# A bidirectional state-space layer with a mixture of experts: expert choice out of PSUM, ScalarE's square root, a first front over four PSUM banks

## The chip, the cores and the metric

The kernel runs on one core of a Trainium2 chip. The metric is the device time of one execution in microseconds (us). PE is TensorE, ACT is ScalarE, DVE is VectorE, POOL is GpSimd, SP is SyncE, which here issues all DMAs. PSUM is the accumulator memory in eight banks of 512 fp32 columns, which PE writes and DVE and ACT read and write; SBUF is the main on-chip memory.

## The reference

Two post-normalized layers run on a batch of 4 sequences of 2048 tokens with 256 features. The first is a selective state-space block (Mamba) in both directions; the second has one shared expert and eight routed ones, of which two are chosen per token. All is fp32.

```python
def mamba_block(x, ...):                    # forward, and on the flipped sequence
    xi, z = split(x @ in_W.T)               # 512 channels each
    xc = silu(conv4(xi) + conv_b)           # causal, 4 taps, per channel
    x_dbl = xc @ xproj_W.T                  # 16 for dt, 16 for B, 16 for C
    dt = softplus(x_dbl[:16] @ dt_W.T + dt_b)
    h = exp(dt * A) * h + (dt * xc) * B     # per channel and each of 16 states, over time
    y = sum_n(h * C) + xc * D
    return (y * silu(z)) @ out_W.T
x = layernorm(x + concat(fwd, bwd) @ proj_W.T + proj_b)
logits = x @ routing_W.T + expert_bias
act = sqrt(softplus(logits))                # 8 per token, the two largest weigh their experts
y = shared(x) + sum_e(weight_e * (silu(x @ W1_e + b1_e) @ W2_e + b2_e))
x = layernorm(x + y)
```

## The kernel before, in words

**Windows.** A chunk is 512 tokens of a sequence, 16 chunks in all. For each chunk and direction there is a window, 32 in all, and each engine has its own list of instructions for a window, written out by hand over 64 slots s (`STEPS`); all engines meet only through semaphores. A slot is one scan on DVE: 32 channels times 4 states fill the 128 partitions, 512 tokens are the columns. Four slots are a group g. For a slot ACT computes `da` = Exp(dt * A) (L640), DVE or POOL computes `u` = dtx * B, and DVE runs the scan h = da * h + u (L919). The first two slots of a group take `u` from DVE (L900, with B copied to the PSUM bank `b_ps` by ACT at the group's third slot, L588), the last two from POOL (L758, two slots in one instruction). POOL then multiplies the group's four h by C (L769, `p`), and PE sums over the states into the bank `y` (L1106, `add_up`, two groups later). The ring of h holds two groups, so a group's scan waits for the `p` of two groups before; the ring of `p` holds two as well, so `p` waits for the `add_up` of two groups before. After each quarter of a window DVE multiplies y by silu(z) (`gate`, L834), and for the sums of the following window PE also starts with D * xc (L1103).

**Front.** During a window the same engines prepare the next one (`front`): PE computes x, the convolution c, z, the projection xp, dt and copies of xc (w) one by one into the one PSUM bank `fb`, and ACT (for w, DVE) empties the bank before the next. The slots are in `PE_SLOTS`, `ACT_SLOTS` and `DVE_SLOTS` (L57 to L68): a name on PE (x1, c1, z1, dt1, w1) is emptied by X1, V1, Z1, D1 on ACT or dx1 on DVE. SX, SP and SZ are the Silu of xc, the Softplus of dt and the Silu of z over all four parts. PE waits in `free_fb` for whatever emptied the product before, and as its queue is in order, all that stands behind waits too. SP writes dt and dtx to DRAM (`keep_dt`, `keep_dtx`) and reads them back spread over partitions (`load_spread`); `load_front` fetches x_t and the weights fw for the front after, once z3 is done.

**Start.** Before window 0 the front runs once alone (`w0`, at the end of each engine's set-up), again through `fb` alone, behind a wait of PE for all small weights (L1133, L1134). Then PE multiplies the output and the projection weights (L1148) and ACT copies the products (L679).

**Experts.** From the second sequence on, each window also does one unit of 256 tokens of the sequence before: 24 units in windows, 8 in a tail. `MOE_PE`, `MOE_ACT`, `MOE_DVE`, `MOE_POOL` (L74 to L85) give the slots. a1, a2 add the parts, b, v, g, e, r, k and n normalize, tr and xt transpose, lg is the router, q1 to q8 choose, up and h are the first expert layer, ct, cb and m spread the choice over partitions and weigh by it, SH is the experts' Silu, dn the second layer, s2 the residual. All of it goes through the PSUM bank `mb`. The choice (L854 to L878): lg adds the bias and puts the logits into SBUF; q1 to q4 (L866) compare each logit with each other of its token, greater and equal, for two blocks of tokens, from SBUF to SBUF; q5 to q7 count for each expert those ahead of it; q8 (L877) keeps the root where the count is under 1.5. The root: sp is ACT's Softplus of 16 columns (L608), beside the front's SP at slot 38, and p1 is POOL's power of 0.5 (L744). POOL's program has p1 at slot 33, ahead of the p of group 8.

**Tail.** The last 8 units go in two rounds of four. `TAIL` (L90) is the order of the phases of both rounds, the same for all engines; in a phase each step is done for the four units in turn. Round two's "start" stands ahead of round one's "mix".

```python
89  ROUNDS = ((1, 2), (0, 3))
90  TAIL = ((0, "start"), (0, "up"), (1, "start"), (0, "mix"), (0, "down"), (1, "up"), (0, "end"),
91          (1, "mix"), (1, "down"), (1, "end"))
96              "up": (("h0", "h1"), ("h2", "h3"), ("h4", "h5"), ("h6", "h7"), ("sp",), ("h8",)),
```

## Time and profile before

| what | us |
|---|---|
| median of 3 runs (lowest to highest) | 4602.94 (4595.94 to 4607.99) |
| the profiled execution, its own time | 4602.28 |
| its span, first to last instruction | 4600.4 |
| busy: POOL / DVE / PE / ACT | 3803.7 / 3694.0 / 3612.9 / 2805.7 |

The profile is of one execution. Busy time is the time in which an engine works on an instruction; waits for a semaphore are not in it. PE's matmuls are pipelined with modelled ends. In the rows, a name such as `p<-h,c_rows` is the tile written and the tiles read, `x4` counts merged instructions, and a bracket or the part after `|` gives the idle time of the engine ahead of it and what ended most of that.

### The profile page before, as it was taken

To read this page: it belongs to the slowest core of one execution; us is meant where nothing else is said; L and a number is where in the kernel's file an instruction comes from. 1 tells how busy PE (TensorE), PEld (TensorE's weight loads), DVE (VectorE), ACT (ScalarE), POOL (GpSimd) and SP (SyncE) were. 2 spreads that over 40 slices of the span, in tenths; PEclk is the share of its full clock that TensorE was granted. 3 is DMA by queue.
4 is the path that set the end of the run, shared out by engine and by line. 5 is a ranking of instruction groups with operands and counts; after the bars stand their busy time and mean duration, and the time that the engine had idled before them with its cause. 6 is when DMAs were issued, how large, how long until landed. Compare 5 with 4: busy or idle time off the path is not lost. (4 is left out here: it accounts for less than half of the span.)

```text
span 4600.4 us, 40673 instructions
## 1 busy us (share of the span) xinstructions
PE 3612.9 (79%) x11794; PEld 1600.4 (35%) x11794; DVE 3694.0 (80%) x4104; ACT 2805.7 (61%) x4643; POOL 3803.7 (83%) x1645
## 2 busy tenths in 40 slices
PE   6777777777888878788878788788788887876787
PEld 2222222223333333333333333333333333333565
DVE  0999989998888888888888888888888888889421
ACT  2666666666666666666666666666666666665422
POOL 0999999998888888888888888888888888888511
PEclk8888888888888888888888888888888888887777
DMA  3333333343333443333443343443334344334200
GB/s 142 117 138 138 138 138 138 138 155 135 126 143 143 147 146 142 120 149 144 152 149 130 130 150 128 157 147 144 140 123 145 141 147 148 141 120 159 68 0 19
DMA packets 169429, 606.35 MB, mean 132 GB/s; under 512 B 16732, under 2 KB 66918, under 8 KB 121591
## 3 DMA queue, kind: packets, MB, share of 16 engines
q1 hardware_dynamic: 169206, 603.77, 35.9%
q8 instruction: 93, 1.52, 0.1%
q14 instruction: 130, 1.06, 0.1%
HBM read 508.81 MB, written 94.90 MB: 131 GB/s over the span
## 5 line engine op out<-in xcount | busy, mean ns | idle before, releaser
L769 POOL TENSOR_TENSOR p<-h,c_rows 128x2048 f32<-128x2048 f32 x512 | 2318.2, 4528 | 360.2 <-DVE h L919 360.0
L919 DVE TENSOR_TENSOR_SCAN h<-da_vec,state,u_vec 128x512 f32<-128x512 f32 x1024 | 1310.4, 1280 | 163.6 <-POOL p L769 46.8
L919 DVE TENSOR_TENSOR_SCAN h<-da_pool,state,u_pool 128x512 f32<-128x512 f32 x1024 | 1255.3, 1261 | 0.0
L758 POOL TENSOR_TENSOR u_pool<-spread,b_rows 128x1024 f32<-128x1024 f32 x512 | 1207.2, 2358 | 35.3 <-DMA spread<-dtx_d 35.3
L640 ACT ACTIVATE da_vec<-spread,a_neg 128x512 f32<-128x512 f32 x1024 | 728.4, 715 | 260.7 <-DVE h L919 260.3
L900 DVE TENSOR_TENSOR u_vec<-b_ps,spread 128x512 f32<-128x512 f32 x1024 | 706.9, 690 | 177.8 <-ACT b_ps L588 164.6
L1015 PE MATMUL fb<-x_t,fw 128*128 128x512 f32 x1024 | 619.8, 737 | 252.6 <-DVE dt L826 111.5
L640 ACT ACTIVATE da_pool<-spread,a_neg 128x512 f32<-128x512 f32 x1024 | 696.2, 680 | 1.4
L1106 PE MATMUL y<-p,fold 128*32 128x512 f32 x4112 | 628.1, 687 | 84.9 <-POOL p L769 84.8
L580 ACT ACTIVATE state<-h,carry 128x4 f32<-128x4 f32 x512 | 152.5, 298 | 759.8 <-DVE h L919 759.3
L1006 PE MATMUL fb<-xi,fw 128*128 128x512 f32 x1024 | 498.9, 632 | 112.4 <-ACT xi L558 112.4
L1015 PEld LDWEIGHTS fb<-x_t,fw 128*128 128x128 f32 x1024 | 209.1, 222 | 610.1 <-issue 237.3
L995 PE MATMUL fb<-xc,ident 128*128 128x512 f32 x256 | 194.9, 851 | 240.7 <-ACT zs L565 157.8
L1006 PEld LDWEIGHTS fb<-xi,fw 128*128 128x128 f32 x1024 | 197.3, 200 | 416.0 <-issue 215.5
L588 ACT COPY b_ps<-b_rows 128x512 f32<-128x512 f32 x512 | 294.4, 575 | 67.4 <-DVE u_vec L900 67.4
L1063 PE MATMUL mb<-large,wbuf 128*128 128x256 f32 x864 | 270.1, 464 | 38.7 <-ACT hid L619 38.7
L1030 PE MATMUL mb<-out_w,zs 128*128 128x256 f32 x1056 | 264.0, 394 | 2.3 <-ACT stage L573 1.4
L1106 PEld LDWEIGHTS y<-p,fold 128*32 128x32 f32 x4112 | 85.1, 113 | 494.5 <-issue 299.2
L1093 PE MATMUL mb<-wbuf,hid 128*128 128x256 f32 x864 | 256.9, 458 | 0.0
L1063 PEld LDWEIGHTS mb<-large,wbuf 128*128 128x128 f32 x864 | 185.7, 227 | 163.8 <-issue 76.1
L1030 PEld LDWEIGHTS mb<-out_w,zs 128*128 128x128 f32 x1056 | 197.2, 193 | 85.3 <-issue 60.6
L1093 PEld LDWEIGHTS mb<-wbuf,hid 128*128 128x128 f32 x864 | 194.7, 233 | 77.0 <-issue 43.7
(261 smaller groups left out, 3611.2 us busy)
## 6 DMA issues: line engine op xcount, KB each, us to landing
spread<-dt_d SPq DMA_DIRECT2D x128, 1024.0 KB, 5.1
spread<-dtx_d SPq DMA_DIRECT2D x128, 1024.0 KB, 7.0
fw<-in_fw SPq DMA_DIRECT2D x33, 2048.0 KB, 12.3
wbuf<-in_w SPq DMA_DIRECT2D x49, 1152.0 KB, 7.5
b_rows<-bc SPq DMA_DIRECT2D x32, 1024.0 KB, 5.0
dt_d<-dt SPq DMA_DIRECT2D x32, 1024.0 KB, 5.0
dtx_d<-dt SPq DMA_DIRECT2D x128, 256.0 KB, 2.5
c_rows<-bc SPq DMA_DIRECT2D x128, 256.0 KB, 4.5
```

The lines of the kernel that those rows point to most:

```text
L588: nc.scalar.copy(b_ps[:, :], b_rows[:, win.d, g % 4, :]).then_inc(s_b_ps, 1)
L640: nc.scalar.activation(out, dt_s[:, i % 2, s % 4, :], ACT.Exp, scale=a_neg[:, win.d, s:s + 1]).then_inc(s_exp, 1)
L758: nc.gpsimd.tensor_tensor(u_pool[:, at:at + 2, :], dtx_s[:, i % 2, 2:4, :], b_rows[:, e, q:q + 1, :].broadcast_to([P, 2, T]), ALU.mult).th ...
L769: nc.gpsimd.tensor_tensor(p[:, to:to + 4, :], h[:, at:at + 4, :], c_rows[:, q:q + 1, :].broadcast_to([P, 4, T]), ALU.mult).then_inc(s_mul, 1)
L900: nc.vector.tensor_tensor(u_vec[:, :], b_ps[:, :], dtx_s[:, i % 2, s % 4, :], ALU.mult).then_inc(s_u_vec, 1)
L919: nc.vector.tensor_tensor_scan(h[:, s % RING, :], da, u, state[:, win.d, s:s + 1], ALU.mult, ALU.add).then_inc(s_scan, 1)
L1006: mm = nc.tensor.matmul(fb[:, :], conv_d[:, i, k, :], xi[:, i % 2, k:k + T], start=(k == 0), stop=(k == TAPS - 1))
L1015: mm = nc.tensor.matmul(fb[:, :], in_w[:, k, col:col + P], x_t[:, k, :], start=(k == 0), stop=(k == 1))
L1030: mm = nc.tensor.matmul(mb[:, 0:DM], zs[:, pd, k, t * P:(t + 1) * P], out_w[:, pd, k, :], start=(k == 0 and pd == 1), stop=(k == NT - 1))
L1063: mm = nc.tensor.matmul(ex.mb[:, (e % 2) * UNIT:(e % 2 + 1) * UNIT], w1[:, k, e, :], ex.x1_t[:, k, :], start=(k == 0), stop=(k == 1))
L1093: mm = nc.tensor.matmul(out, ex.hid[:, e - 1, t * P:(t + 1) * P], w2[:, e - 1, :], start=False, stop=(e == EALL))
L1106: mm = nc.tensor.matmul(y[SUB * c:SUB * (c + 1), :], fold[:, :], p[:, 4 * (g % P_GROUPS) + c, :], start=False, stop=(q == 3))
```

## The change

Choice: the logits with their bias stay in PSUM (`lg`) and are copied to SBUF as well (`lc`); the comparisons (now q1, q2, for both blocks at once), the tie-break and the sum (q3, q4) each have one operand in PSUM; q5 reduces, q6 is the former q8. The first expert product waits for q4, as it writes the same bank. Root: `rt`, an ACT Sqrt behind `sp`; POOL's p1 goes. First front: four banks in turn, and PE waits for weights only where they are used; A's Exp moves behind SZ. The slots of fronts and experts move, TAIL puts round two's start behind round one's mix, and SP issues a few DMAs in another order.

```diff
 PE_SLOTS = table(
-    (-5, "x0"), (-2, "c0"), (1, "x1"), (3, "c1"), (6, "x2"), (9, "c2"), (12, "x3"), (15, "c3"), (19, "z0"),
-    (22, "xp"), (26, "dt0"), (28, "dt1"), (30, "dt2"), (32, "dt3"), (34, "z1"), (37, "w0"), (40, "z2"), (42, "w1"),
-    (45, "z3"), (47, "w2"), (50, "w3"))
+    (-5, "x0"), (-2, "c0"), (2, "x1"), (4, "c1"), (6, "x2"), (9, "c2"), (12, "x3"), (15, "c3"), (19, "z0"),
+    (22, "xp"), (26, "dt0"), (28, "dt1"), (30, "dt2"), (32, "dt3"), (34, "w0"), (40, "z1"), (42, "w1"), (45, "z2"),
+    (47, "w2"), (50, "z3"), (52, "w3"))
+ORDER = [name for slot in sorted(PE_SLOTS) for name in PE_SLOTS[slot]]
...
-PROJ_ACT = {13: 0, 17: 1, 20: 2, 23: 3}
+PROJ_ACT = {13: 0, 17: 1, 20: 2, 22: 3}
 ACT_SLOTS = table(
     (1, "X0"), (5, "V0"), (7, "X1"), (10, "V1"), (12, "X2"), (16, "V2"), (18, "X3"), (22, "V3"), (22, "SX"),
-    (25, "Z0"), (28, "XP"), (31, "D0"), (33, "D1"), (35, "D2"), (37, "D3"), (38, "SP"), (40, "Z1"), (45, "Z2"),
-    (50, "Z3"), (53, "SZ"))
-DVE_SLOTS = table((39, "dx0"), (44, "dx1"), (49, "dx2"), (52, "dx3"))
+    (25, "Z0"), (28, "XP"), (31, "D0"), (33, "D1"), (35, "D2"), (37, "D3"), (38, "SP"), (45, "Z1"), (50, "Z2"),
+    (55, "Z3"), (58, "SZ"))
+DVE_SLOTS = table((39, "dx0"), (44, "dx1"), (49, "dx2"), (55, "dx3"))
...
-MOE_PE = table((20, "tr"), (21, "lg"), *[(s, f"up{g}") for g, s in enumerate((25, 27, 30, 33, 36))], (41, "ct"),
-               *[(s, f"cb{g}") for g, s in enumerate((43, 46, 48, 50))],
-               *[(s, f"dn{k}") for k, s in enumerate((52, 53, 55, 56, 57))])
-MOE_ACT = table((20, "n0"), (20, "n1"), (24, "xt"), (30, "h0"), (30, "h1"), (32, "h2"), (32, "h3"), (35, "h4"), (35, "h5"),
-                (37, "h6"), (37, "h7"), (38, "sp"), (41, "h8"), (45, "ct"), (45, "SH"),
+MOE_PE = table((20, "tr"), (21, "lg"), *[(s, f"up{g}") for g, s in enumerate((25, 27, 30, 37, 40))], (43, "ct"),
+               *[(s, f"cb{g}") for g, s in enumerate((44, 47, 49, 51))],
+               *[(s, f"dn{k}") for k, s in enumerate((53, 54, 55, 57, 58))])
+MOE_ACT = table((20, "n0"), (20, "n1"), (24, "xt"), (30, "h0"), (30, "h1"), (32, "h2"), (32, "h3"), (38, "sp"), (38, "rt"),
+                (39, "h4"), (39, "h5"), (42, "h6"), (42, "h7"), (45, "h8"), (46, "SH"), (47, "ct"),
...
-MOE_DVE = table((14, "b0"), (14, "b1"), (14, "v0"), (14, "v1"), (22, "lg"), (23, "q1"),
-                (23, "q2"), (24, "q3"), (24, "q4"), (25, "q5"), (26, "q6"), (27, "q7"), (40, "q8"),
-                *[(s, f"m{g}") for g, s in enumerate((45, 47, 49, 51))], (59, "s2"),
+MOE_DVE = table((14, "b0"), (14, "b1"), (14, "v0"), (14, "v1"), (24, "lg"), (24, "lc"), (24, "q1"),
+                (24, "q2"), (25, "q3"), (25, "q4"), (25, "q5"), (42, "q6"),
+                *[(s, f"m{g}") for g, s in enumerate((46, 48, 50, 52))], (60, "s2"),
                 (60, "b2"), (60, "b3"), (61, "v2"), (61, "v3"))
-MOE_POOL = table((3, "a1"), (7, "a2"), (11, "g1"), (11, "e1"), (11, "r1"), (11, "k1"), (33, "p1"),
+MOE_POOL = table((3, "a1"), (7, "a2"), (11, "g1"), (11, "e1"), (11, "r1"), (11, "k1"),
...
-TAIL = ((0, "start"), (0, "up"), (1, "start"), (0, "mix"), (0, "down"), (1, "up"), (0, "end"),
+TAIL = ((0, "start"), (0, "up"), (0, "mix"), (1, "start"), (0, "down"), (1, "up"), (0, "end"),
...
-            "up": (("h0", "h1"), ("h2", "h3"), ("h4", "h5"), ("h6", "h7"), ("sp",), ("h8",)),
-            "mix": (("ct",), ("SH",)), "down": (), "end": (("n2", "n3"),)}
-TAIL_DVE = {"start": (("b0", "b1", "v0", "v1"),), "up": (("lg",), ("q1", "q2", "q3", "q4", "q5", "q6", "q7"), ("q8",)),
+            "up": (("h0", "h1"), ("h2", "h3"), ("sp", "rt"), ("h4", "h5"), ("h6", "h7"), ("h8",)),
+            "mix": (("SH",), ("ct",)), "down": (), "end": (("n2", "n3"),)}
+TAIL_DVE = {"start": (("b0", "b1", "v0", "v1"),), "up": (("lg", "lc", "q1", "q2", "q3", "q4", "q5"), ("q6",)),
             "mix": (("m0",), ("m1",), ("m2",), ("m3",)), "down": (("s2",),), "end": (("b2", "b3", "v2", "v3"),)}
-TAIL_POOL = {"start": (("a1", "a2"), ("g1", "e1", "r1", "k1")), "up": (("p1",),), "mix": (), "down": (),
+TAIL_POOL = {"start": (("a1", "a2"), ("g1", "e1", "r1", "k1")), "up": (), "mix": (), "down": (),
              "end": (("g2", "e2", "r2", "k2"),)}
...
+        def front_bank(win, name):
+            return (fb, u_vec, mb, y)[ORDER.index(name) % 4] if win.j is None else fb
...
             sp.dma_start(x_t[:, :, :], a["x_t"][0]).then_inc(s_xload, 16)
+            sp.dma_start(conv_b[:, :, :], a["conv_b"]).then_inc(s_conv_b, 16)
             sp.dma_start(fw[:, :], a["fw"][0]).then_inc(s_fw, 16)
...
             keep_dt(w0)
-            for i in range(NT):
+            keep_dtx(w0, 0)
+            load_spread(w0, 0, 1)
+            load_front(w0)
+            for i in range(1, NT):
                 keep_dtx(w0, i)
-                if i == 0:
-                    load_spread(w0, 0, 1)
             for q in range(4):
                 load_c(w0, q)
-            load_front(w0)
...
                     keep_dt(win)
+                    keep_dtx(win, 0)
                 if experts:
                     load_w2(win)
                 if not win.last:
-                    keep_dtx(win, 0)
                     keep_dtx(win, 1)
                     load_spread(win, 0, 1)
+                    keep_dtx(win, 2)
                     load_front(win)
-                    keep_dtx(win, 2)
                     keep_dtx(win, 3)
...
+                elif name == "rt":
+                    act.wait_ge(ex.m_act, win.unit(ex.m_act, MACT_AT["sp"]))
+                    op = nc.scalar.activation(ex.root[:, :], ex.soft[:, :], ACT.Sqrt)
...
-                elif name == "p1":
-                    pool.wait_ge(ex.m_act, win.unit(ex.m_act, MACT_AT["sp"]))
-                    op = nc.gpsimd.tensor_tensor(ex.root[:, :], ex.soft[:, :], half[:, :], ALU.pow)
...
-                        op = stt(out[:, t, :, :], other, 1.0, own, ALU.mult, cmp)
...
+                    in_ps = ex.mb[:, 0:2 * NEXP].rearrange("p (t e) -> p t e", t=2)
+                    other = in_ps.unsqueeze(2).broadcast_to([P, 2, NEXP, NEXP])
+                    own = ex.logit[:, :, :].unsqueeze(3).broadcast_to([P, 2, NEXP, NEXP])
+                    same = ex.mb[:, pairs:2 * pairs]
+                        op = nc.vector.tensor_tensor(in_ps, in_ps, router_b[:, :, :], ALU.add)
+                        op = nc.vector.tensor_copy(ex.logit[:, :, :], in_ps)
+                        op = nc.vector.tensor_tensor(ex.cmp_gt[:, :, :, :], other, own, ALU.is_gt)
+                        op = nc.vector.tensor_tensor(same.rearrange("p (t e o) -> p t e o", t=2, e=NEXP), other, own, ALU.is_equal)
+                        op = nc.vector.tensor_tensor(same, same, before[:, :], ALU.mult)
+                        op = nc.vector.tensor_tensor(gt, gt, same, ALU.add)
+                        op = nc.vector.tensor_reduce(ex.rank[:, :, :], ex.cmp_gt[:, :, :, :], AX.X, ALU.add)
...
-                        pe.wait_ge(ex.m_dve, win.unit(ex.m_dve, MDVE_AT["lg"]))
+                        pe.wait_ge(ex.m_dve, win.unit(ex.m_dve, MDVE_AT["q4"]))
...
-            pe.wait_ge(s_w, 8 * 16)
-            pe.wait_ge(s_w2, 3 * 16)
             pe.wait_ge(s_set_pool, 2)
...
+                    if name == "xp":
+                        pe.wait_ge(s_w, 7 * 16)
+                        pe.wait_ge(s_set_dve, 7)
                     front(w0, name)
```

## Rows read from the trace of the kernel before

**Rows 1.** Stretches: us, busy PE, PEld, DVE, ACT, POOL, clock, DMA
```profile
0.00:114.70 114.70, 70.33 (x129) 27.20 (x130) 9.79 (x14) 29.90 (x43) 7.02 (x19) 0.83 0.39 142
...
114.70:1033.10 918.40, 687.93 (x2084) 227.61 (x2083) 834.57 (x848) 614.73 (x1008) 878.00 (x319) 0.82 0.37 138
...
1171.40:4175.00 3003.60, 2429.62 (x8044) 1076.35 (x8040) 2560.00 (x2817) 1931.45 (x3191) 2616.08 (x1123) 0.85 0.39 141
...
4175.00:4301.00 126.00, 77.75 (x282) 37.71 (x282) 114.77 (x121) 64.66 (x116) 113.79 (x42) 0.70 0.32 112
...
4301.00:4600.40 299.40, 233.52 (x888) 182.49 (x888) 58.21 (x177) 78.07 (x146) 70.62 (x97) 0.76 0.06 21
```

**Rows 2.** The same view inside one steady window, 2126.9 to 2263.4 us
```profile
2165.40:2193.90 28.50, 23.08 (x78) 9.95 (x77) 25.84 (x28) 18.37 (x33) 23.72 (x11) 0.86 0.13 44
...
2187.44:2193.91 6.47, 5.54 (x18) 2.61 (x11) 6.20 (x7) 4.73 (x10) 6.47 (x3) 0.76 0.00 0
...
2193.90:2212.00 18.10, 12.81 (x45) 5.17 (x48) 13.81 (x15) 15.35 (x26) 13.84 (x5) 0.78 0.68 245
...
2240.20:2263.40 23.20, 21.84 (x82) 11.98 (x78) 21.19 (x27) 9.94 (x19) 19.23 (x7) 0.87 0.53 173
```

**Rows 3.** Timeline of DVE, group 6 of that window: start, us
```profile
2176.89 4.85 DVE L866 SCALAR_TENSOR_TENSOR small<-small 128x64 f32<-128x64 f32 x2
```

**Rows 4.** Groups by line, DVE: busy us, mean ns | idle before
```profile
L866 DVE SCALAR_TENSOR_TENSOR small<-small 128x64 f32<-128x64 f32 x96 | 135.7, 1453 | 0.0
...
L870 DVE SCALAR_TENSOR_TENSOR small<-small,before 128x128 f32<-128x128 f32 x24 | 6.4, 267 | 0.0
...
L866 DVE SCALAR_TENSOR_TENSOR u_pool<-u_pool 128x64 f32<-128x64 f32 x32 | 5.0, 218 | 0.0
```

**Rows 5.** Timeline of POOL, groups 5 to 8, idle before in brackets
```profile
2179.32 2.35 POOL L758 TENSOR_TENSOR u_pool<-spread,b_rows 128x1024 f32<-128x1024 f32 x1
...
2186.57 4.53 POOL L769 TENSOR_TENSOR p<-h,c_rows 128x2048 f32<-128x2048 f32 x1 [4.78 <-DVE h L919]
...
2204.47 2.93 POOL L744 TENSOR_TENSOR small<-small,half 128x16 f32<-128x16 f32 x1 [4.26 <-ACT small L608]
```

**Rows 6.** Timeline of DVE, groups 10 and 11 of that window
```profile
2213.17 1.06 DVE L877 SCALAR_TENSOR_TENSOR small<-small 128x16 f32<-128x16 f32 x1
...
2221.78 0.70 DVE L900 TENSOR_TENSOR u_vec<-b_ps,spread 128x512 f32<-128x512 f32 x1 [2.87 <-ACT b_ps L588]
```

**Rows 7.** Timeline of ScalarE, slot 38 of that window
```profile
2201.08 1.28 ACT L543 ACT_TABLE_LOAD   x1
...
2202.37 1.91 ACT L543 ACTIVATE dt<-dt 128x2048 f32<-128x2048 f32 x1
...
2204.19 0.20 ACT L608 ACTIVATE small<-small 128x16 f32<-128x16 f32 x1
```

**Rows 8.** The start: groups by line, a DMA issue, timeline
```profile
L1015 PE MATMUL fb<-x_t,fw 128*128 128x512 f32 x32 | 23.0, 859 | 27.5 <-DMA thin<-in_proj_b 20.2 <-DVE dt L826 3.6 <-ACT xc L561 3.1
...
L992 PE MATMUL fb<-rows,thin 17*128 17x512 f32 x8 | 6.4, 888 | 2.7 <-ACT dt L553 2.0 <-ACT rows L547 0.7
...
L826 DVE TENSOR_TENSOR dt<-fb,dt 128x512 f32<-128x512 f32 x4 | 2.8, 692 | 81.9 <-DMA dt_d<-dt 66.5 <-PE fb L995 15.4
...
fw<-in_fw SPq DMA_DIRECT2D x1, 2048.0 KB, 8.8
...
108.32 3.75 PE L1015 MATMUL fb<-x_t,fw 128*128 128x512 f32 x4 [5.52 <-DMA fw<-in_fw]
```

**Rows 9.** Timelines of DVE and POOL at the start of a plain window
```profile
702.80 0.69 DVE L834 TENSOR_TENSOR zs<-y,zs 128x512 f32<-128x512 f32 x1 [3.84 <-PE y L1106]
...
705.94 4.56 POOL L769 TENSOR_TENSOR p<-h,c_rows 128x2048 f32<-128x2048 f32 x1 [2.74 <-DVE h L919]
```

**Rows 10.** Timelines of PE and POOL in the tail
```profile
4387.96 1.12 PE L1043 MATMUL b_ps<-ident,spread 128*128 128x128 f32 x4 [23.61 <-ACT spread L598]
...
4363.38 11.48 POOL L744 TENSOR_TENSOR u_pool<-u_pool,half 128x16 f32<-128x16 f32 x4 [38.92 <-ACT u_pool L608]
```

109 lines of the change are left out of this document (57 added, 52 removed).

## The prediction

> **What bounds the kernel now.** I read the stages first. The table of stretches [rows 1] cuts the profiled span of 4600.4 us at first scans: a start of 114.7 us, eight windows without expert work in 918.4 us (114.8 each), 22 steady windows with expert work in 3003.6 us (136.5 each; one more ahead of them has the 138.3 us between the rows), a last window of 126.0 us without a next front, and a tail of 299.4 us. An expert window costs 21.7 us more than a plain one. Per steady window POOL is busy 2616.08 / 22 = 118.9 us, DVE 116.4 and PE 110.4: no engine fills 136.5 us. In a plain window POOL works 878.00 / 8 = 109.8 of 114.8 us; there POOL is the bound. The expert windows lose their time to waits between engines, and one such window, read in stretches of groups of four scans [rows 2], shows where. A bare group takes 6.47 us (POOL 6.47, DVE 6.20 busy). Groups 5 to 7 take 28.5 us and groups 8 and 9 18.1.
>
> **Where the 21.7 us go.** In group 6 two of the comparisons that choose the experts (L866) hold DVE for 4.85 us [rows 3]. In windows one takes 1453 ns on average, 4 x 1.45 = 5.8 us per unit; in the tail, with POOL idle, the same takes 218 ns [rows 4]. POOL's list explains it [rows 5]: its multiply of 2179.32 ran 2.35 us, to 2181.67, and DVE's pair ends at 2176.89 + 4.85 = 2181.74. A comparison of two SBUF operands waits until POOL's instruction has ended. DVE is late by this, and POOL then waits 4.78 us for the scan. Two groups on POOL waits 4.26 us for ScalarE's Softplus, ahead of the power 0.5 (L744, 2.93 us). These three, 12.0 us, are the larger part of the difference.
>
> **The change, part by part.**
>
> *Choice of experts, 24 units in windows.* Out go the four comparisons, 5.8 us, and three short steps behind them; in come a copy and five operations of 128 columns or fewer, each with one PSUM operand or a reduction. No row shows a comparison out of PSUM. Below stands the same width out of SBUF with POOL idle, 0.27 us [rows 4]; above, 1.45 us as now. I take 0.27, because the 512-wide multiply with a PSUM operand has its 0.70 us under a busy POOL [rows 6]. Seven operations in a chain, with about 0.05 us between them, are some 2.3 us. The router's sum (lg) goes two slots later, behind PE's matmul for it. The final multiply (now q6) keeps two SBUF operands, so its 1.06 us [rows 6] stays; by POOL's phase it may be 0.2 to 4.5.
>
> *Square root.* POOL loses 2.93 us and the wait of 4.26. ScalarE gets one Sqrt of 16 columns, which no row has. Below it is a Softplus of that width, 0.20 us; above it 0.20 plus a load, 1.28. A load stands before the Softplus, so I take 1.5 [rows 7]. It comes between Softplus and the next Exp, where DVE then waits for b_ps. In exchange h4 to h7 and a z copy leave the slots ahead, so by the walk Softplus starts some 3.5 us sooner after its group. I keep 1 us of new waiting at slot 40. If that cover failed, the 1.5 would show whole.
> The Trainium skill (ScalarE: Activation LUTs, What ACT_TABLE_LOAD costs) counts about 2.66 us for a switch, a drain included, and asks to batch calls by set, which speaks against a Sqrt behind every Softplus. The trace differs: load at 2201.08, 1.28 us, and the Softplus behind it starts at 2202.37 [rows 7].
>
> *Middle of a window.* By these durations group 5 takes 7.3 us (bare, and a gate), group 6 8.8 (bare, and the 2.3), group 7 6.5, so 22.6 instead of 28.5; groups 8 and 9 take 15.5 instead of 18.1 (two bare ones, a gate, a dx, and the 1 us). POOL, at 6.8 us a turn, keeps up. Slot 40 comes 8.5 us sooner. The bounds are 3.5 (DVE's own 5.8 - 2.3; the power's time comes back as another wait) and 12 (all three stalls go, none comes).
> After slot 40 the experts' Silu goes behind the b_ps copy of slot 46, so the 2.87 us that DVE waits there go [rows 6]. Against that, PE gets z1 and up4 into this part; it is busy 21.84 of the last 23.2 us already [rows 2]; cb1 stands behind w2, which waits for Z2 at slot 50 (by the walk m1 is 1.8 us late), and dn begins 2 us later. With what the shifted m, dx and s2 steps save I take 3.5 us gained, between 6 gained and 2 lost. Together **12 us per window**, 136.5 to 124.5; times 23 is 276 us. In the last window only the first part counts: 9 us.
> A check: POOL's floor becomes 118.9 - 2.9 = 116.0 us; at plain windows' share, 109.8 of 114.8, that is 121.3.
>
> *DMA queue.* z3 goes from slot 45 to 50, so x_t and fw are fetched later. In my walk z3 ends at 101.5 of 124.5 us, x0 of the next window starts at 119.6, and fw landed 8.8 us after its issue at the start [rows 8]; with a busier queue, up to 13. Then 5 us of cover are left. Without them PE would stand at x0 with the sum of group 13 behind it, us for us on POOL. dtx0 goes ahead of the w2 load, and that load is wanted some 20 us later. dtx2 now stands ahead of x_t and fw; z3 has to wait for dx2 anyway, so it costs nothing.
>
> *Plain windows.* x1 and c1 go one slot later, so the last sum of the window before passes ahead of c1: DVE's 3.84 us at the gate and POOL's 2.74 behind it go [rows 9]. SZ moves behind a b_ps copy as well. Of POOL's 114.8 - 109.8 = 5.0 idle us I take 3.5, between 1 and 5; times 8, 28 us. In expert windows the gate's wait is covered by POOL and counts nothing.
>
> *Start.* (a) PE waits 20.2 us for the small weights. fw lands 8.8 us after its issue, which now is the third, so x0 starts near 10.4: 9.7 us. (b) With four banks the matmuls don't wait for the copy before: of 3.1 us of idle behind xc copies and 2.7 before L992 I take 5.3. (c) The four dx wait 15.4 us for w products behind z copies; with w0, w1 ready and w2, z3, w3 left to come I keep 5: 10.5 gained. (d) load_front passes three dtx stores and four c loads; PE waits 5.52 us for fw today, and I take 5 [rows 8]. Sum **31 us**, between 24 and 36: (a) is sure, (b) and (c) shrink if PE's clock stays at its lower level.
>
> *Tail.* PE stands 23.61 us because round two's start, ahead of round one's mix, waits behind four powers (11.48 us) on POOL [rows 10]. That goes. But sp and rt alternate over four units: eight loads where one was, 8 x 1.28 + 8 x 0.20 = 11.8 us of ScalarE, and up3 waits behind them, by the walk 7 us in each round. Silu now precedes the ct copies, 9 us for PE; round two's start then waits 10 us for its normalization, whose DVE part follows all m. I get 1 us gained, between 9 lost and 12 gained.
>
> **Sum.** 31 + 28 + 276 + 9 + 1 = 345 us. The profiled execution took 4602.28 us itself, 1.9 more than its span and 0.7 less than the median 4602.94, so one base serves both: 4602 - 345 = **4257 us**.
> By the 2.66 us a switch of the Trainium skill (ScalarE: Activation LUTs), 24 units and 14 extra loads of the tail would cost 1.38 us more each, 52 us, and the sum would be 4309.
>
> **Rivals.**
> (1) *PE becomes the bound.* Its order is fixed, and a front that waits on the one bank fb holds all behind it. For it: 110.4 us of work in 124.5 leave 14 us for waits, and today they are 26. Against it: many of them are there only because DVE and POOL are late. If 5 us of the 12 are gained, it is 4602 - 31 - 28 - 115 - 5 = 4423. Chance 0.12.
> (2) *POOL runs nearly without a gap*: 118 us per window, 18.5 x 23 = 426 and 9, so 4602 - 59 - 435 = 4108. For it: plain windows come close. Against it: PE again. Chance 0.06.
> (3) *The change doesn't do what it says*: the comparisons still wait for POOL and the expert windows stay: 4602 - 31 - 28 = 4543. Against it: the 0.70 us of a PSUM operand [rows 6]. Chance 0.04.
> (4) *Slower.* The Sqrt load holds h4 and h5, up3 on PE waits for h5, the sum of group 8 stands behind up3, and POOL's p of group 10 waits in turn. It decides from a stall of 14.5 us per unit: the 12 gained and 59 / 24 of start and plain windows. At 17 it is 4602 - 59 + 24 x 5 = 4663. For it: ScalarE is the busiest engine in groups 8 and 9, 15.35 of 18.1 us [rows 2]. Against it: Softplus starts sooner. Chance 0.04.
>
> **How the numbers follow.** The forecast has 0.74. In it and in rivals 1 to 3 the kernel is faster by over 0.3% (14 us, about what a measurement here can tell from none): 0.94 with the weak end of 3 and 4 left to same, 0.02; slower 0.04. The bounds of a window, 7 to 17 us gained, move the sum by 115 either way, the rest by some 15. I cut both ends a little: 4160 to 4385 holds the forecast and the nearer parts of rivals 1 and 2.
>
> **What would show it.** Right: no power on POOL between windows' p; comparisons of 0.3 us; POOL idle under 2 us before each p of groups 5 to 9; the first scan near 84 us; windows of 122 to 127 us; a tail near 299 us with sixteen loads at sp and rt. Wrong: windows over 130 us, PE gaps of 5 us before up3 or cb1, PE waiting for fw, the first scan after 95 us.

## The result and the profile after

The median of the changed kernel is 4469.59 us (4467.25 to 4473.52, four runs) against 4601.81 us of the kernel before: a ratio of 0.971, 95% interval 0.970 to 0.973, 132 us less. The prediction said 4257, range 4160 to 4385: right in sign, with 38% of the gain. The profiled span is 4467.8 us, 132.6 less than before, and it splits as follows. Means of windows are taken here and below between first scans.

| part | before, us | after, us | gained | predicted |
|---|---|---|---|---|
| start, to the first scan | 114.7 | 91.5 | 23.2 | 31 |
| 8 plain windows | 918.4 (114.8 each) | 913.5 (114.2 each) | 4.9 | 28 |
| first window with experts | 138.3 | 133.6 | 4.7 | 12 |
| 22 more | 3003.6 (136.5 each) | 2904.95 (132.0 each) | 98.7 | 264 |
| last window | 126.0 | 118.5 | 7.5 | 9 |
| tail | 299.4 | 305.8 | -6.4 | 1 |

The rows after that answer to [rows 1] are these. The columns are the stretch, its length, the busy time of PE, PEld, DVE, ACT and POOL, PE's granted clock, the DMA share and GB/s.

```profile
0.00:91.48 91.48, 64.00 (x131) 27.52 (x132) 9.69 (x14) 29.62 (x43) 6.99 (x18) 0.89 0.45 164
91.48:1005.00 913.52, 699.01 (x2089) 226.01 (x2091) 835.54 (x849) 615.60 (x1008) 879.96 (x319) 0.82 0.38 140
1138.55:4043.50 2904.95, 2363.49 (x8048) 1045.81 (x8040) 2441.66 (x2795) 1961.13 (x3234) 2553.07 (x1101) 0.88 0.40 146
4162.00:4467.80 305.80, 240.80 (x888) 189.94 (x888) 57.95 (x170) 97.99 (x168) 47.74 (x89) 0.76 0.07 22
```

POOL is busy 2553.07 / 22 = 116.05 us per window, as the prediction had it (116.0); but the windows are 16 us longer than that.

**Inside a window.** The windows with experts are no longer alike: they run 129.7, 129.7, 136.5, 133.2 us over and over. The same view cuts one of 129.67 us (called the good one below) and one of 136.50 (the bad one) at the scans of groups 5, 8, 10 and 13 (groups 0 to 4 take 38.4 and 38.7, before 38.4). In [rows 2] groups 5 to 7 took 28.50, 8 and 9 18.10, 13 to 15 23.20, and so 10 to 12 28.2 (2212.0 to 2240.2).

```profile
2365.04:2388.85 23.81, 21.71 (x75) 8.48 (x74) 20.96 (x27) 18.39 (x33) 23.81 (x11) 0.86 0.13 48
2388.85:2404.67 15.82, 8.36 (x32) 3.99 (x32) 13.78 (x14) 13.45 (x20) 15.50 (x5) 0.85 0.58 216
2404.67:2433.75 29.08, 21.67 (x63) 8.23 (x62) 21.77 (x24) 17.66 (x29) 18.61 (x7) 0.79 0.34 131
2433.75:2456.29 22.54, 21.92 (x92) 11.27 (x92) 21.76 (x29) 15.66 (x24) 20.70 (x7) 1.00 0.71 249
...
2495.02:2519.52 24.50, 20.79 (x76) 8.86 (x77) 20.94 (x26) 19.23 (x34) 23.90 (x11) 0.92 0.15 53
2519.52:2536.98 17.46, 10.00 (x33) 4.74 (x32) 13.90 (x15) 13.45 (x20) 15.43 (x5) 0.70 0.53 196
2536.98:2566.52 29.54, 22.14 (x64) 8.40 (x63) 21.78 (x25) 17.66 (x29) 18.61 (x7) 0.79 0.35 129
2566.52:2592.79 26.27, 26.27 (x92) 13.31 (x90) 21.98 (x28) 15.76 (x24) 20.63 (x7) 0.80 0.54 187
```

The first two stretches, the middle of the window, gained 7.0 us in the good window and 4.6 in the bad one (predicted 8.5). The last two gained nothing in the good one (51.6 us, before 51.4) and lost 4.4 in the bad one (55.8), where the prediction had 3.5 gained. In groups 13 to 15 the two have the same 92 matmuls and nearly the same work on DVE, ACT and POOL, but granted clocks of 1.00 and 0.80.

The comparisons did what was said of them; a timeline of DVE in group 6 answers to [rows 3]:

```profile
2375.39 0.29 DVE L869 TENSOR_TENSOR small<-mb,small 128x128 f32<-128x128 f32 x1
2375.60 0.29 DVE L872 TENSOR_TENSOR mb<-mb,small 128x128 f32<-128x128 f32 x1
```

0.29 us for 128 columns, with POOL busy; 0.27 was taken. The time is lost behind them. Three timelines of the good window show where. ScalarE at slot 38, to compare with [rows 7]:

```profile
2393.71 1.28 ACT L547 ACT_TABLE_LOAD   x1
2395.00 1.91 ACT L547 ACTIVATE dt<-dt 128x2048 f32<-128x2048 f32 x1
2396.82 0.20 ACT L611 ACTIVATE small<-small 128x16 f32<-128x16 f32 x1
2397.04 1.28 ACT L614 ACT_TABLE_LOAD   x1
2398.33 0.22 ACT L614 ACTIVATE small<-small 128x16 f32<-128x16 f32 x1
...
2398.76 1.28 ACT L646 ACT_TABLE_LOAD   x1
2400.05 0.69 ACT L646 ACTIVATE da_pool<-spread,a_neg 128x512 f32<-128x512 f32 x1
2400.68 0.82 ACT L625 ACTIVATE hid<-mb,b 128x256 f32<-128x256 f32 x2
```

PE behind it, with the idle time ahead of an instruction in brackets:

```profile
2401.55 3.78 PE L1079 MATMUL mb<-large,wbuf 128*128 128x256 f32 x8 [6.79 <-ACT hid L625]
...
2418.24 2.07 PE L1093 MATMUL mb<-thin,ident 9*128 9x256 f32 x4 [5.43 <-ACT thin L621]
2420.24 3.67 PE L1031 MATMUL fb<-x_t,fw 128*128 128x512 f32 x4
2424.59 1.12 PE L1011 MATMUL fb<-xc,ident 128*128 128x512 f32 x2 [0.68 <-ACT zs L570]
2425.64 1.12 PE L1093 MATMUL mb<-thin,ident 9*128 9x256 f32 x4
```

DVE's m0 and m1, which multiply by what cb0 and cb1 have spread:

```profile
2420.35 0.69 DVE L895 TENSOR_TENSOR hid<-hid,mb 128x512 f32<-128x512 f32 x1 [2.19 <-PE mb L1093]
...
2426.80 0.69 DVE L895 TENSOR_TENSOR hid<-hid,mb 128x512 f32<-128x512 f32 x1 [2.58 <-PE mb L1093]
```

The Sqrt costs ScalarE its 1.28 + 0.22, as taken, but h4 and h5 (L625) now wait behind the whole burst, and PE stands 6.79 us before up3, where in the kernel before it stood under half a microsecond in all windows but one. It stands another 5.43 before cb0, for the ct copy (L621), which is behind the experts' Silu. After each stand it runs at the lower of its two clocks: cb0 takes 2.07 us for four matmuls and z2 (L1031) 3.67, where cb1 takes 1.12 and a z elsewhere 1.98. DVE then waits for cb0 and for cb1, which stands behind w2 (L1011), and w2 behind the copy of z2.

**Plain windows.** DVE's wait of 3.84 us at the gate of slot 5 [rows 9] is gone, and another one has come at the gate of slot 21, every second window. The timeline of DVE in such a window:

```profile
701.10 0.69 DVE L837 TENSOR_TENSOR zs<-y,zs 128x512 f32<-128x512 f32 x1 [4.24 <-PE y L1122]
```

ScalarE's timeline ahead of it:

```profile
697.04 0.37 ACT L578 COPY stage<-mb 128x256 f32<-128x256 f32 x1 [4.89 <-PE mb L1046]
697.31 0.69 ACT L566 ACTIVATE xc<-fb,conv_b 128x512 f32<-128x512 f32 x1
```

PE's, at x0 before the window and at z0 in it:

```profile
647.75 2.78 PE L1031 MATMUL fb<-x_t,fw 128*128 128x512 f32 x4 [2.04 <-DMA fw<-in_fw]
...
698.05 1.98 PE L1031 MATMUL fb<-x_t,fw 128*128 128x512 f32 x4 [1.05 <-ACT xc L566]
```

ScalarE stands 4.89 us at the fourth projection copy (stage), which the diff moved from slot 23 to 22, ahead of V3 (L566). V3, PE's z0 and the sum that the gate waits for come after it. PE also waits 2 to 3.6 us for fw at x0, in plain windows and not in those with experts, where the prediction had looked.

**Start and tail.** The first row of PE's timeline answers to the first of [rows 8]: x0 starts at 13.44 us, released by SP's own increment (L348).

```profile
13.44 3.75 PE L1031 MATMUL fb<-x_t,fw 128*128 128x512 f32 x4 [13.44 <-SPq L348]
```

In the tail PE's stand of 23.61 us [rows 10] is gone, and its timeline has these instead, over two rounds:

```profile
4224.33 3.78 PE L1079 MATMUL mb<-fw,wbuf 128*128 128x256 f32 x8 [6.97 <-ACT h L625]
4247.69 2.07 PE L1093 MATMUL mb<-h,ident 9*128 9x256 f32 x4 [9.25 <-ACT h L621]
4279.94 1.12 PE L1059 MATMUL b_ps<-ident,spread 128*128 128x128 f32 x4 [4.58 <-ACT spread L603]
...
4360.63 3.78 PE L1079 MATMUL b_ps<-spread,wbuf 128*128 128x256 f32 x8 [6.97 <-ACT h L625]
4388.03 2.07 PE L1093 MATMUL b_ps<-h,ident 9*128 9x256 f32 x4 [13.18 <-ACT h L621]
```

Two are up3 behind the loads of Softplus and Sqrt of four units (6.97 each), two cb0 behind the experts' Silu (9.25 and 13.18), one is round two's start (4.58).

### The profile page after: what moved, and what is told of

The parts are those of the page before. It is cut to its first block and busy times, and to the rows that moved or that the text cites. A ratio compares the mean times of both kernels' runs of the same rounds, so it can differ in the third digit from the quotient of the medians.

```text
span 4467.8 us, 40783 instructions
## 1 busy us (share of the span) xinstructions
PE 3556.0 (80%) x11794; PEld 1577.5 (35%) x11794; DVE 3565.0 (80%) x4072; ACT 2858.4 (64%) x4713; POOL 3713.7 (83%) x1612
## 5 line engine op out<-in xcount | busy, mean ns | idle before, releaser
L930 DVE TENSOR_TENSOR_SCAN h<-da_pool,state,u_pool 128x512 f32<-128x512 f32 x1024 | 1260.6, 1262 | 14.5 <-ACT da_pool L646 13.9
L1031 PE MATMUL fb<-x_t,fw 128*128 128x512 f32 x1004 | 629.5, 760 | 247.3 <-ACT xc L566 147.5
L646 ACT ACTIVATE da_vec<-spread,a_neg 128x512 f32<-128x512 f32 x1024 | 716.6, 714 | 64.5 <-DVE h L930 63.9
L1122 PE MATMUL y<-p,fold 128*32 128x512 f32 x4112 | 613.0, 672 | 27.7 <-POOL p L773 27.6
L1022 PE MATMUL fb<-xi,fw 128*128 128x512 f32 x992 | 472.8, 620 | 53.4 <-ACT xi L563 53.4
L1031 PEld LDWEIGHTS fb<-x_t,fw 128*128 128x128 f32 x1004 | 206.0, 225 | 587.2 <-issue 267.4
L1022 PEld LDWEIGHTS fb<-xi,fw 128*128 128x128 f32 x992 | 187.3, 196 | 332.2 <-issue 232.7
L1093 PE MATMUL mb<-thin,ident 9*128 9x256 f32 x384 | 146.0, 512 | 129.0 <-ACT thin L621 126.3
L1109 PE MATMUL mb<-wbuf,hid 128*128 128x256 f32 x864 | 231.3, 423 | 0.0
L1011 PE MATMUL fb<-xc,ident 128*128 128x512 f32 x252 | 164.9, 741 | 53.0 <-ACT zs L570 32.0
```

What stands on the lines that cost most here:

```text
L646: nc.scalar.activation(out, dt_s[:, i % 2, s % 4, :], ACT.Exp, scale=a_neg[:, win.d, s:s + 1]).then_inc(s_exp, 1)
L930: nc.vector.tensor_tensor_scan(h[:, s % RING, :], da, u, state[:, win.d, s:s + 1], ALU.mult, ALU.add).then_inc(s_scan, 1)
L1022: mm = nc.tensor.matmul(ps[:, :], conv_d[:, i, k, :], xi[:, i % 2, k:k + T], start=(k == 0), stop=(k == TAPS - 1))
L1031: mm = nc.tensor.matmul(ps[:, :], in_w[:, k, col:col + P], x_t[:, k, :], start=(k == 0), stop=(k == 1))
L1109: mm = nc.tensor.matmul(out, ex.hid[:, e - 1, t * P:(t + 1) * P], w2[:, e - 1, :], start=False, stop=(e == EALL))
L1122: mm = nc.tensor.matmul(y[SUB * c:SUB * (c + 1), :], fold[:, :], p[:, 4 * (g % P_GROUPS) + c, :], start=False, stop=(q == 3))
```

## The experiments

All edits are made to the kernel after unless said otherwise. In the short diffs a slot table is cut to the entries that change. "Expert" is the mean of the same 22 windows, "plain" of the eight, both from the profile of the run; ratios are to the kernel before, with a 95% interval.

| run | median us | ratio (interval) | plain | expert | tail |
|---|---|---|---|---|---|
| after | 4469.59 | 0.971 (0.970 to 0.973) | 114.2 | 132.0 | 305.8 |
| e1_old_slots | 4508.85 | 0.980 (0.979 to 0.982) | 114.9 | 134.8 | 275.3 |
| e2_ct_first | 4431.31 | 0.963 (0.962 to 0.965) | 114.2 | 131.4 | 285.0 |
| e3_h_early | 4399.33 | 0.956 (0.955 to 0.958) | 114.3 | 129.7 | 294.7 |
| e4_front_old | 4544.85 | 0.988 (0.986 to 0.989) | 115.7 | 134.8 | 305.5 |
| e5_both | 4379.20 | 0.952 (0.950 to 0.953) | 114.3 | 129.7 | 274.5 |
| e6_pow_back | 4392.90 | 0.955 (0.953 to 0.956) | 114.2 | 129.7 | 285.0 |
| e7_z2_early | 4450.69 | 0.967 (0.966 to 0.969) | 114.3 | 131.4 | 305.9 |
| e8_fw_split | 4476.10 | 0.973 (0.971 to 0.974) | 114.2 | 132.7 | 305.8 |
| e9_cb1_early | 4410.97 | 0.959 (0.956 to 0.961) | 114.2 | 129.7 | 305.2 |
| e10_choice_alone | 4499.57 | 0.978 (0.975 to 0.980) | 114.8 | 133.3 | 294.1 |
| e11_gate0 | 4513.56 | 0.981 (0.979 to 0.983) | 110.9 | 135.3 | 305.7 |
| e12_pow_mix | 4345.02 | 0.944 (0.942 to 0.946) | 110.9 | 129.7 | 264.4 |
| e13_z0_only | 4311.42 | 0.937 (0.936 to 0.939) | 114.3 | 127.1 | 264.4 |
| e14_pow_cb | 4298.65 | 0.935 (0.933 to 0.936) | 114.5 | 126.5 | 264.4 |
| e15_sqrt_cb | 4306.96 | 0.936 (0.935 to 0.938) | 114.2 | 126.5 | 275.6 |
| e16_stage23 | 4267.12 | 0.927 (0.926 to 0.929) | 111.0 | 126.3 | 264.4 |

The lengths of the windows go in steps, and this limits what a row can show. Two neighbouring steady windows with experts together take, in 339 of the 378 overlapping pairs of the 18 profiles, within 0.3 us of 252.7, 256.1, 259.4, 262.9, 266.2, 269.7 or 273.0 us: some 3.4 us apart, so that a mean window moves in steps of 1.7. Five kernels (e3, e5, e6, e9, e12) have 129.7 although their insides differ: on average over the 22 windows, groups 5 to 9 take 40.6 us in e6 and 43.4 in e12, groups 10 to 15 take 50.7 and 47.9. Windows of equal length therefore do not show that an edit cost or gave nothing, and the gains of single edits need not add up. What makes the steps is not shown by any run here.

### Do the moved slots eat the gain? (e1, e4, e10)

e1 puts every slot of a window back and keeps the choice out of PSUM and the Sqrt:

```diff
-    ... (34, "w0"), (40, "z1"), (42, "w1"), (45, "z2"), (47, "w2"), (50, "z3"), (52, "w3"))
+    ... (34, "z1"), (37, "w0"), (40, "z2"), (42, "w1"), (45, "z3"), (47, "w2"), (50, "w3"))
-... (38, "sp"), (38, "rt"), (39, "h4"), (39, "h5"), (42, "h6"), (42, "h7"), (45, "h8"), (46, "SH"), (47, "ct"),
+... (35, "h4"), (35, "h5"), (37, "h6"), (37, "h7"), (38, "sp"), (38, "rt"), (41, "h8"), (45, "ct"), (45, "SH"),
```

> The kernel after with all slots of a window (front, experts, gates' order, DMA order) put back where they were before; the choice out of PSUM, the Sqrt, the start and the tail's phase order stay, ScalarE's steps in the tail go back to the old order, with Softplus and Sqrt in two passes. Theory A (the moved slots cost what the choice gave: after slot 40 a window of the changed kernel is about 4 us worse than before): expert windows of 126 to 130 us, mean, instead of 132.3, and in all 4340 to 4420. Rival D (the waits after slot 40 are only the next bound, PE or ScalarE, that any faster window meets): expert windows of 131 to 134, in all 4440 to 4500. Plain windows: 114.8 as before (by both), as PE waits for fw no more and DVE waits at the first gate again. Tail: by the walk of the prediction the two waits of 7 us before up3 and those of 9 and 13 us behind the experts' Silu go, so 280 to 290 us instead of 305.8.

Expert windows took 134.8 us and the whole 4508.85: both theories had them shorter. So the moved slots are no loss in sum, but 2.8 us of the 4.5 gained per window; theory A, as put, is wrong. The tail, with Softplus and Sqrt in two passes and the ct copy first, took 275.3 us, 30.5 less than after.

e4 puts only the front's z and w products and SP's order back:

```diff
-    ... (34, "w0"), (40, "z1"), (42, "w1"), (45, "z2"), (47, "w2"), (50, "z3"), (52, "w3"))
+    ... (34, "z1"), (37, "w0"), (40, "z2"), (42, "w1"), (45, "z3"), (47, "w2"), (50, "w3"))
```

> The kernel after with z1 to z3, w0 to w3 and SZ back in their old slots and load_front ahead of dtx2 again; the experts' slots stay. Theory C (the moved z products load PE where it is busiest and make fw late): plain windows lose PE's waits of 2 to 3.6 us for fw and take 111 to 113 us each, expert windows 128 to 131, in all 4380 to 4430. Theories A1 and B (the order of the experts' steps on ScalarE): expert windows 131 to 134, only the plain windows gain 1 to 2 us each, in all 4440 to 4470.

It is slower by 75 us, and plain windows are longer by 1.5 us although PE no longer waits for fw at x0 in any of them. Theory C is wrong: with the new slots of the experts, the new order of the front is a gain.

e10 takes e1 and gives POOL its power back, so that of the window's changes the choice is left alone:

```diff
-                (37, "h6"), (37, "h7"), (38, "sp"), (38, "rt"), (41, "h8"), ...
+                (37, "h6"), (37, "h7"), (38, "sp"), (41, "h8"), ...
-MOE_POOL = table(... (11, "k1"),
+MOE_POOL = table(... (11, "k1"), (33, "p1"),
```

> e1 with the power 0.5 on POOL again: of the window's changes only the choice out of PSUM is left, in the old slots (start and tail's phase order as in the kernel after). Theory E (the Sqrt costs more than the power it replaces, in the old slots too): expert windows of 131 to 133 us against 134.8 in e1, which is the 3.5 to 5.5 us that the comparisons held DVE, in all 4435 to 4490. Rival (the Sqrt is dear only where it stands ahead of h4; in the old order it stands behind h7): windows 134.5 to 137, in all 4505 to 4560.

133.3 us a window: the choice by itself is worth 136.5 - 133.3 = 3.2 us, two of the steps, near the 3.5 that the prediction gave as its lower bound (DVE's own 5.8 - 2.3). With the Sqrt in place of the power, in these slots, 1.5 of it is lost (e1). The median lies 10 us above the range given: the tail, with the powers on POOL, is 18.8 us longer than in e1, and the last window, 128.3 us, 5.5.

### Which steps of the experts hold the window? (e2, e3, e5, e6, e7, e9)

e2 puts the ct copy ahead of the Silu:

```diff
-                ... (45, "h8"), (46, "SH"), (47, "ct"),
+                ... (45, "h8"), (46, "ct"), (46, "SH"),
-            "mix": (("SH",), ("ct",)),
+            "mix": (("ct",), ("SH",)),
```

> The kernel after with ScalarE's ct copy ahead of the experts' Silu, in windows and in the tail. Theory A1 (PE stands 5.4 us before cb0 because the copy waits behind the Silu and its two table loads; PE's clock then falls, and m0 and m1 come 2.2 and 2.6 us late): these two waits shrink to under 1 us each, expert windows of 127 to 130, in all 4370 to 4420. Rival B (the waits come from the burst of Softplus, Sqrt and loads at slot 38, which holds h4, up3 and the clock): windows 131 to 133, in all 4440 to 4465. Tail 285 to 295 by both, since the waits of 9.25 and 13.2 us before cb0 go there.

0.6 us a window: 131.4 is what rival B had, and m1's wait stayed, at 2.48 us. The median lies 9 us under B's range. The tail gained 20.8 us, nearly the 9.25 + 13.18 that PE stood there before cb0.

e3 puts h4 to h7 ahead of Softplus and Sqrt:

```diff
-enumerate((25, 27, 30, 37, 40))     (38, "sp"), (38, "rt"), (39, "h4"), (39, "h5"), (42, "h6"), (42, "h7"),
+enumerate((25, 27, 30, 33, 36))     (35, "h4"), (35, "h5"), (37, "h6"), (37, "h7"), (38, "sp"), (38, "rt"),
```

> The kernel after with h4 to h7 ahead of the Softplus and the Sqrt again (slots 35 and 37, up3 and up4 at 33 and 36), in windows and tail. Rival B (the burst at slot 38 is what costs: PE stands 6.8 us before up3 and runs the next 20 products at the lower clock): expert windows of 127 to 130, the b_ps waits of 1.2 and 1.8 us in groups 9 and 10 gone, in all 4370 to 4420. Theory A1 (the ct copy behind the Silu): windows 131 to 133, in all 4440 to 4465. A third outcome is that Softplus comes later, as the prediction assumed (3.5 us), and the wait for b_ps at slot 40 grows: windows over 133.

129.7 us: theory B is right in size. The windows are alike again (129.4 and 130.0), without the 136.5. The tail gained 11.1 us.

e5 has both edits.

> The kernel after with h4 to h7 ahead of Softplus and Sqrt (e3) and the ct copy ahead of the experts' Silu (e2). Theory A1 (what is left in e3 is DVE's wait of 2.6 to 4.6 us for cb1, and it hangs on the ct copy): that wait goes, expert windows of 126 to 128 us, in all 4310 to 4345. Rival A2 (cb1 stands behind w2 and z2, whose copy Z2 has its slot at 50, whatever the ct copy does): only what e2 gave by itself comes on top, expert windows 128.5 to 129.5, in all 4355 to 4380. Tail by both 270 to 280, as in e1.

129.7 again: rival A2 came nearest. What the ct copy gave alone does not come on top, and DVE still waits 2.48 us for cb1.

e6 leaves the slots and puts the power back on POOL, at slot 33 (and in the tail):

```diff
-    ... (32, "h3"), (38, "sp"), (38, "rt"), (39, "h4"), ...
+    ... (32, "h3"), (38, "sp"), (39, "h4"), ...
-MOE_POOL = table(... (11, "k1"),
+MOE_POOL = table(... (11, "k1"), (33, "p1"),
```

> The kernel after with the power 0.5 on POOL again in place of ScalarE's Sqrt (windows and tail); everything else stays. The prediction counted POOL's 2.93 and 4.26 us among the three stalls that go and gave back 1 us for the Sqrt: by that, expert windows of 135 to 139 us, in all 4540 to 4630. Rival (the Sqrt's load and the reload of Exp hold h4, up3 and b_ps for as long as POOL's power held POOL, so the swap is worth little): windows 131 to 134, in all 4445 to 4500. The tail loses its alternating loads (7 us twice before up3 go) and gets 11.5 us of powers twice back on POOL.

The surprise of the study: giving POOL its 2.93 us back makes the kernel 77 us faster (2.3 us a window, 20.8 in the tail). Neither theory had that. PE's timeline in one of its windows:

```profile
2370.59 3.50 PE L1083 MATMUL mb<-large,wbuf 128*128 128x256 f32 x8 [5.26 <-ACT hid L625]
```

POOL's at the same place:

```profile
2367.67 2.93 POOL L747 TENSOR_TENSOR small<-small,half 128x16 f32<-128x16 f32 x1 [2.08 <-ACT small L614]
```

PE's stand before up3 falls from 6.79 to 5.26 us, by the 1.5 of the Sqrt; POOL waits 2.08 (3.8 in every other window) and works 2.93, which it had to spare: in groups 11 and 12 of the kernel after it stands 4.9 and 4.0 us anyway.

e7 moves z2 into PE's stand before cb0:

```diff
-    ... (42, "w1"), (45, "z2"), (47, "w2"),
+    ... (42, "w1"), (44, "z2"), (47, "w2"),
```

> The kernel after with one step moved: PE's z2 at slot 44, ahead of cb0, into the 5.4 us in which PE stands for the ct copy. Theory A2 (m1 is late because w2 and so cb1 wait for z2, which ran behind cb0 and at half clock): DVE's wait of 2.6 us before m1 goes, expert windows of 128 to 130, mean, in all 4375 to 4420. Theory A1 (only the ct copy's place matters): windows as after, 132 to 133, in all 4455 to 4480.

131.4, between the two: PE's stand is used, but w2 and cb1 still wait for the copy of z2 on ScalarE, and DVE 1.89 us for cb1. e9 moves cb1 instead, ahead of w2:

```diff
-               *[(s, f"cb{g}") for g, s in enumerate((44, 47, 49, 51))],
+               *[(s, f"cb{g}") for g, s in enumerate((44, 46, 49, 51))],
```

> The kernel after with one step moved: PE's cb1 at slot 46, ahead of w2 at 47. Theory A2 (m1 waits 2.6 us because cb1 stands behind w2, and w2 behind ScalarE's copy Z2 of slot 50): m1's wait goes, and m2, dn and s2 come sooner; expert windows of 128 to 130.5 us, mean, in all 4370 to 4430. Rival (by then POOL and PE are late anyway, or w2 now delays dx2 by as much): windows 131.5 to 132.5, in all 4450 to 4475.

129.7 us a window and 59 us in all from one number; A2 holds, with a wait of 1.0 us left. PE's timeline has cb1 right behind z2,

```profile
2395.53 1.29 PE L1093 MATMUL mb<-thin,ident 9*128 9x256 f32 x4
```

and DVE's the wait before m1, 1.04 instead of 2.58 us:

```profile
2396.86 0.69 DVE L895 TENSOR_TENSOR hid<-hid,mb 128x512 f32<-128x512 f32 x1 [1.04 <-PE mb L1093]
```

### Do these add up, and what does the Sqrt cost by itself? (e12, e14, e15)

e12 is e6 with p1 at slot 37, e2, e9 and the two steps of e11 (below).

> e6 (power on POOL) with p1 one group later on POOL (slot 37), the ct copy ahead of the Silu (e2), cb1 at 46 (e9), and e11's two steps. If e6's gain, the ct copy and cb1 add up (E and A2): expert windows of 124.5 to 127.5 us, plain ones 112 to 113.5, tail 265 to 280, in all 4260 to 4330. If DVE and POOL meet another wait at once: expert windows 128 to 130, in all 4350 to 4385.

129.7 us once more: the second outcome, and 5 us under its range in all. e11's steps cost 3 us in group 5 (11.8 us, in e13 8.9). e14 is e12 without them; e15 is e5 with e9, so it keeps the Sqrt.

> e12 without e11's two steps: power on POOL at slot 37, ct copy first, cb1 ahead of w2. Theory E with A2 (Sqrt, ct copy and cb1 are what the windows of the changed kernel lost, and their gains add up where no new wait takes their place): expert windows of 124.5 to 127 us, plain ones 114.2, in all 4260 to 4310. Rival G (some other chain ends at 129.6 whatever is mended; six of the kernels so far have windows of just that length): expert windows 129 to 130, in all 4365 to 4390.

> e5 (Sqrt kept, h4 to h7 ahead of it, ct copy first) with cb1 at 46 as well: the kernel after with everything mended but the Sqrt. Theory E (the Sqrt between Softplus and the next Exp makes DVE wait 3.2 us for b_ps in group 8 and POOL 4.1 us behind it): expert windows of 126.5 to 128.5 us, 1.5 to 3 more than e14, in all 4300 to 4345. Rival (in this order Sqrt costs no more than the power): within 0.7 us a window of e14. Rival G: 129 to 130, in all 4365 to 4380.

Both have windows of 126.5 us: there is no chain that ends at 129.6, and with h4 to h7 ahead of the Sqrt and cb1 ahead of w2 a window is as long as with the power, as the rival had it. Theory E was wrong about its length; the Sqrt's place was dear. That the Sqrt itself costs nothing is not shown, given the steps: groups 5 to 9 take 42.3 us in e15 and 39.4 in e14, and groups 10 to 15 make up for it, 45.7 and 48.6. The 8 us between the two medians lie in the tail (264.4 and 275.6): in e15 Softplus and Sqrt of four units stand behind h4 to h7, and DVE's q6 waits 32.26 and 30.76 us for them, where in e14 it waits for POOL, 19.05 and 14.72 us for the first of the four units and 2.68 for each of the others. In the windows of e14 the power waits for nothing, as at slot 37 the Softplus is done; in the kernel before, POOL waited 98.9 us for it in all. The group of POOL's power (busy, mean ns, idle before):

```profile
L747 POOL TENSOR_TENSOR small<-small,half 128x16 f32<-128x16 f32 x24 | 70.6, 2942 | 0.0
```

A window of e14, in the view of stretches, has more work on POOL than the kernel after, 118.98 us, and is shorter:

```profile
2264.10:2390.41 126.31, 106.29 (x362) 46.54 (x362) 113.19 (x127) 87.58 (x146) 118.98 (x52) 0.88 0.42 153
```

### The plain windows (e8, e11, e13, e16)

e8 loads fw in two halves, the one for x and z first, each with a semaphore of its own:

```diff
-                sp.dma_start(fw[:, :], a["fw"][win.d]).then_inc(s_fw, 16)
+                sp.dma_start(fw[:, 0:4 * DI], a["fw"][win.d][:, 0:4 * DI]).then_inc(s_fw, 16)
+                sp.dma_start(fw[:, 4 * DI:], a["fw"][win.d][:, 4 * DI:]).then_inc(s_fc, 16)
```

> The kernel after with fw loaded in two halves, each with its own semaphore, so that x0 waits for half of the 2 MB only. Theory C1 (PE stands 2.0 to 3.7 us for fw before each plain window, and from there it is PE that sets the gate of slot 21, where DVE waits 4.2 us in every second window): plain windows of 112 to 113.5 us, 10 to 25 us less in all, 4440 to 4460. Rival C2 (that gate waits for the four projections and V3 on PE and ScalarE, whatever x0 does): plain windows as after, 112.4 and 116.0, in all 4465 to 4475. Expert windows as after by both, since fw has 4 us or more of cover there.

x0 no longer waits for fw; PE's timeline before the same window:

```profile
643.03 1.98 PE L1036 MATMUL fb<-x_t,fw 128*128 128x512 f32 x4 [0.83 <-DVE dt L832]
```

The gate in DVE's timeline waits exactly as long as it did:

```profile
697.60 0.69 DVE L840 TENSOR_TENSOR zs<-y,zs 128x512 f32<-128x512 f32 x1 [4.24 <-PE y L1127]
```

So a wait of 2 to 3.6 us for a DMA was worth nothing here; C2 holds. Windows with experts (132.7) have the lengths 129.7, 136.5 and 133.2 of the kernel after in another mix. e11 lets V3 go ahead of the copy and the sum ahead of z0:

```diff
-PROJ_ACT = {13: 0, 17: 1, 20: 2, 22: 3}        (15, "c3"), (19, "z0"),
+PROJ_ACT = {13: 0, 17: 1, 20: 2, 23: 3}        (15, "c3"), (21, "z0"),
```

> The kernel after with PE's z0 at slot 21 (behind the sum of group 3, which the gate of slot 21 waits for) and ScalarE's fourth projection copy at 23 again (behind V3). Theory C2 (the 4.2 us that DVE waits at this gate in every second plain window are z0's 1.9 us and its wait of 1.05 us for V3, ahead of the sum): plain windows of 112 to 113.5 us each, some 12 us less in all, expert windows as after, 4450 to 4462. Rival (it only moves to the next gate or to b_ps): 4465 to 4475.

Plain windows fell to 110.9, more than expected, and those with experts rose by 3.3, which was not expected. PE in e12, which has the same steps, shows why: tr (L1063) waits for this copy, the copy now stands behind SX and its table load, and the Softplus's group starts late.

```profile
2314.59 1.09 PE L1063 MATMUL mb<-ident,large 128*128 128x128 f32 x4 [2.99 <-ACT stage L579]
```

e13 is e12 with the copy back at 22, so that only z0 has moved.

> e12 with ScalarE's fourth projection copy back at slot 22, so that of e11's two steps only z0 at slot 21 is left. Theory F (it was the copy at slot 23, behind SX and its table load, that held tr and with it Softplus's group and b_ps by 3 us in expert windows; z0 behind the sum is what the plain windows gain by): expert windows 124.5 to 127, plain ones 110 to 112.5, in all 4235 to 4285. Rival (z0 behind tr is what holds the expert windows): expert windows 128.5 to 130, in all 4330 to 4360.

Plain windows 114.3, where Theory F had 110 to 112.5: z0 gives nothing there, the copy was all of it. In windows with experts, back at 127.1, the copy was the loss, as Theory F had it. e16 is e14 with the copy at 23 in plain windows only:

```diff
-                    if s in PROJ_ACT:
-                        stage_out(win, PROJ_ACT[s])
+                    proj = PROJ_ACT if experts else {13: 0, 17: 1, 20: 2, 23: 3}
+                    if s in proj:
+                        stage_out(win, proj[s])
```

> e14 with ScalarE's fourth projection copy at slot 23, behind V3, in the plain windows only (z0 stays at 19). Theory C3 (in plain windows V3, and behind it z0 and the sum that the gate of slot 21 waits for, stand behind this copy, which waits for PE's fourth projection): plain windows of 110 to 113 us instead of 114.4, in all 4270 to 4290. Rival (it takes z0 behind the sum as well, both steps of e11 together): plain windows 113.5 to 115, in all 4293 to 4302. Expert windows 126.3 by both.

111.0 us a plain window, 3.5 less, and 4267.12 in all: 0.927 of the kernel before, the fastest version here. ScalarE now works through V3 and SX (L540) in the time in which it stood, and DVE's gate waits 2.67 instead of 4.24. ScalarE's timeline:

```profile
679.33 0.69 ACT L567 ACTIVATE xc<-fb,conv_b 128x512 f32<-128x512 f32 x1 [1.35 <-PE fb L1027]
...
685.37 0.37 ACT L579 COPY stage<-mb 128x256 f32<-128x256 f32 x1
```

DVE's:

```profile
685.62 0.69 DVE L842 TENSOR_TENSOR zs<-y,zs 128x512 f32<-128x512 f32 x1 [2.67 <-PE y L1127]
```

## Why the prediction was right or wrong

**Middle of a window: right in kind, high by 1 to 4 us.** "Slot 40 comes 8.5 us sooner" became 7.0 in the good windows and 4.6 in the bad ones, on average over the 22 windows 6.5. The comparisons, the chain of seven operations and the end of POOL's two waits came as described.

**"After slot 40 ... I take 3.5 us gained": the step that failed.** Nothing to -4.4 came, on average -2.0: of the 7.5 us missing per window this term has 5.5. The text named a culprit and priced it too low, and left one out: "m1 is 1.8 us late" behind w2 was 2.58, and m0's 2.19 was not priced at all. The ct copy behind the Silu was written down for the tail (9 us) and forgotten for the window. Mending cb1 alone gave back 2.3 us a window (e9), cb1 with h4 to h7 and the ct copy 5.6 (e15), where windows of 126.5 are within the forecast's 122 to 127. In e15 groups 10 to 15 take 45.7 us, 5.8 less than before: with these steps in another order the part after slot 40 gains. The text adds its gains as if a window could have any length; the steps of 1.7 us were not in it.

**The Sqrt: price right, bill wrong.** 1.5 us of ScalarE was measured as taken. What was missed is that sp and rt now stand ahead of h4 to h7. The prediction booked that as a gain ("Softplus starts some 3.5 us sooner") and put its loss into rival 4, which began to count only at 14.5 us. Here it was 2.3 us a window (e3, e6). And "POOL loses 2.93 us and the wait of 4.26" counted a wait that the power's slot made: at slot 37 it is zero, and the windows with the power (e14) are as short as without it (e15).

The Trainium skill (ScalarE: Activation LUTs, What ACT_TABLE_LOAD costs) would have every switch at some 2.66 us. The trace has 1.28, and the next instruction starts 0.01 us later; the sum by that page, 4309, was nearer to the result, but not by this cause, since every load in the profile after takes 1.28.

**Plain windows: 28 us predicted, 5 came.** The mechanism was right, and the wait at slot 5 did go. The diff's `PROJ_ACT` line, one slot for one copy, was not costed at all; it held V3, and the wait came back at slot 21. With the copy at its old slot the windows are 111.0 (e16), 3.8 below before; 3.5 was the term.

**fw: "us for us" was wrong.** The waits came, in the plain windows, and their removal changed nothing (e8).

**Start: 23.2 for 31.** (a) x0 started at 13.44, not 10.4, so 6.7 for 9.7: its release was SP's own preset of the semaphore (L348), which stands behind its list of 18 loads; fw itself took 10.5 us to land, not 8.8, and was there at 12.2. (b) and (c) gave 11.8 for 15.8 (x0 to the first product of the output weights: 72.4 us before, 60.6 after). A's Exp, moved behind SZ, now holds the copies of those products: 2.9 lost, not costed. (d) gave 7.5 for 5, of which 1.9 is that window 0's x0 takes 1.90 us in place of 3.75. Profiles of kernels with the same start have their first scan at 87.2 to 93.2 us, so this term is not known better than to some 6 us from one profile.

**Tail: -6.4 for 1,** within the bounds of 9 lost and 12 gained. The waits before up3 came as walked (6.97 for 7, twice). The one behind the Silu was priced once, at 9, and came twice, 9.25 and 13.18; round two's start cost 4.58 for 10. The text's own waits (7, 7, 9 and 10 for the 23.61 that goes) come to 9 lost, its lower bound; from what its 1 us gained follows it doesn't say.

**Rivals.** The result lies between rival 1 (4423: PE's fixed order makes the waits, 5 of 12 gained; 4.5 came) and rival 3 (4543). Its mechanism is in part rival 1's, as moves in PE's order alone gain (e7, e9), and in part that of rival 4, where the Sqrt holds h4 and h5 and up3 waits (e3, e6). That PE became the bound is not shown: it is busy 107.4 of 132.0 us. At 0.12, with a range that left its time out, rival 1 was held too unlikely for a case that the trace spoke for: PE was busy 21.84 of 23.2 us there.

**Its own signs.** Of its signs of being wrong three came: windows over 130 us (132.0), a stand of PE of over 5 us before up3 (6.79), and PE waiting for fw, though that one cost nothing (e8).

**Left open.** That the clock alone makes 136.5 out of 129.7 rests on two windows of one program with the same work (1.00 and 0.80), not on an edit: keeping PE busy while it stands was not tried, as no PSUM bank is free there. Why the good and the bad windows follow each other in a period of four, and why the lengths of all kernels go in the same steps, is not shown either.

## What to carry to other kernels

Price every line of a diff, the single slot too: one copy moved by one slot was worth 28 us, the whole term it undid. When an operation leaves a crowded engine, look at what stands behind it on the engine that takes it over, and first try the cheaper remedy of giving it another slot where it is. A wait in the trace is a gain only if nothing else ends as late: read the next wait in the same group before summing. And before a gain is divided among edits, see whether the lengths of the windows go in steps.

## What the runs showed of the hardware that was not expected

PE's granted clock differs between windows with the same work. After PE has stood 6.79 and 5.43 us the trace shows the next matmuls at the lower of its levels (1.2 instead of 2.4 GHz), in good and bad windows alike. z3, ahead of which PE stands 1.30 us, is slow in both as well (3.45 us in the good one and 3.10 in the bad one, for 1.98 elsewhere); but in the good one PE is back at the higher level before the second expert layer, and in the bad one it isn't. PE's timeline has dn (L1109) so, in the good window and in the bad one:

```profile
2437.42 4.15 PE L1109 MATMUL mb<-wbuf,hid 128*128 128x256 f32 x18
...
2572.93 6.28 PE L1109 MATMUL mb<-wbuf,hid 128*128 128x256 f32 x18
```

and DVE's has a wait for it at s2 in the bad one, which the good one lacks:

```profile
2586.01 0.69 DVE L899 TENSOR_TENSOR large<-large,mb 128x512 f32<-128x512 f32 x1 [3.29 <-PE mb L1109]
```

These 3.29 us are about half of the 6.8 us between the two windows. The Trainium skill (TensorE: Matmul & The Clock Gate, Part 1: The HAM clock gate) puts the penalty of the ramp, for modeling, at under 1% of a typical kernel span. It says this of the warm-up; here the level falls again inside the windows, and this one wait is 2.5% of a window of 129.7 us, because DVE behind PE waits for it.
